# Front items and norms of a Mamba and mixture-of-experts block divided into smaller items, and three loop turns written out

**Profile.** How to read it: one execution, slowest core, us unless ns; L and a number is a source line. 1 busy time by engine, 2 the same in 40 slices (tenths; PEclk the granted TensorE clock), 3 DMA queues, 4 the chain that set the end, 5 groups by cost and what they waited for, 6 DMA issues and landing times. The chain is left out here.

```text
span 1840.9 us, 24162 instructions
## 1 busy us (share of the span) xinstructions
PE 1573.1 (85%) x7088; PEld 1142.4 (62%) x7088; DVE 1276.3 (69%) x2085; ACT 842.0 (46%) x1676; POOL 982.9 (53%) x1048
## 2 busy tenths in 40 slices
PE   6878888777778989898988988999987989868979
PEld 5765556565666655665665655665655656657768
DVE  4536994588868866787758868687657766579531
ACT  4535543455535553455525653355524444345323
POOL 2533675255437654376545755376634666448635
PEclk9989999889899999999999999999997899969989
DMA  7952223332323232232223222242222222225434
GB/s 238 321 169 95 93 79 103 109 98 75 110 80 128 75 100 81 82 133 75 97 88 112 85 76 98 74 146 87 87 85 72 83 96 98 91 66 171 147 99 153
DMA packets 72294, 200.44 MB, mean 109 GB/s; under 512 B 9920, under 2 KB 22432, under 8 KB 71776
## 3 DMA queue, kind: packets, MB, share of 16 engines
q1 hardware_dynamic: 63968, 173.65, 28.4%
q0 software_dynamic: 8192, 25.17, 4.7%
HBM read 173.62 MB, written 23.59 MB: 107 GB/s over the span
## 5 line engine op out<-in xcount | busy, mean ns | idle before, releaser
L695 PE MATMUL gub<-x_hi,wr 128*128 128x512 f32 (+1 forms) x1040 | 430.5, 414 | 81.0 <-DVE hid L1064 71.2
L1349 POOL TENSOR_TENSOR ring<-ring 128x512 f32<-128x512 f32 x192 | 252.8, 1317 | 339.9 <-DVE ring L1229 339.3
L1328 POOL TENSOR_TENSOR hid<-hid,u_sb 128x512 f32<-128x512 f32 (+1 forms) x260 | 288.5, 1109 | 262.0 <-ACT u_sb L928 179.1
L776 PE MATMUL acc<-hid,w_down 128*128 128x512 f32 (+1 forms) x1040 | 410.7, 521 | 3.0 <-POOL hid L1328 1.8
L697 PE MATMUL gub<-x_hi,wr 128*128 128x512 f32 (+1 forms) x1040 | 374.3, 360 | 0.0
L696 PE MATMUL gub<-x_lo,wr 128*128 128x512 f32 (+1 forms) x1040 | 373.6, 359 | 0.0
L1223 DVE TENSOR_TENSOR_SCAN ring<-decays,side 128x512 f32<-128x512 f32 x256 | 310.4, 1213 | 23.9 <-ACT decays L1026 18.8
L928 ACT ACTIVATE u_sb<-gub 128x512 f32<-128x512 f32 (+1 forms) x260 | 132.4, 509 | 351.4 <-PE gub L697 350.5
L938 ACT ACTIVATE hid<-gub 128x256 f32<-128x256 f32 (+1 forms) x324 | 155.9, 483 | 298.1 <-PE gub L697 172.0
L695 PEld LDWEIGHTS gub<-x_hi,wr 128*128 128x128 f32 x1040 | 207.1, 199 | 129.2 <-issue 49.9
L1336 POOL TENSOR_TENSOR hid<-hid,weight 128x512 f32<-128x512 f32 (+1 forms) x240 | 265.9, 1108 | 16.9 <-POOL hid L1328 3.3
(11 more groups left out here) (121 smaller groups left out, 1869.5 us busy)
## 6 DMA issues: line engine op xcount, KB each, us to landing
wr<-w_halves SPq DMA_DIRECT2D x234, 512.0 KB, 3.3
wm_gu<-in_w_mlp POOLq DMA_DIRECT2D x64, 256.0 KB, 3.0
w_halves<-wr SPq DMA_DIRECT2D x26, 512.0 KB, 5.0
wm_down<-in_w_mlp POOLq DMA_DIRECT2D x64, 128.0 KB, 2.6
w_raw<-in_w_gu SPq DMA_DIRECT2D x26, 256.0 KB, 5.2
rows<-parts SPq DMA_DIRECT2D x16, 384.0 KB, 2.3
cst<-rows SPq DMA_DIRECT2D x48, 128.0 KB, 2.6
xin<-in_x SPq DMA_DIRECT2D x8, 256.0 KB, 3.5
```

Source lines behind the costliest of these rows:

```text
L695: mm(out, w[:, 0, half, k, :], x_hi[:, k, a:b], start=(k == 0), stop=False)
L776: last = mm(acc[k][:, a:b], w, h[:, a:b], start=(c == 0), stop=(c == (MLP_CHUNKS if mlp else FFN_CHUNKS) - 1))
L1328: nc.gpsimd.tensor_tensor(h, h, u_sb[c % USLOTS][:, a:b], ALU.mult).then_inc(sem["hidden"], 1)
L1349: add(ysum, ysum, ring[:, u % 3], ALU.add).then_inc(sem["y_sum"], 1)
```

**Starting point.**

- time, median of 3: 1841.88 us (1839.49 to 1848.33)
- profiled execution, its time and its span: 1842.69 us, 1840.9 us
- granted TensorE clock, mean: 0.938
- PE busy, weight loads busy: 1573.1 us (85%), 1142.4 us (62%)
- DVE busy: 1276.3 us (69%)
- ACT busy: 842.0 us (46%)
- POOL busy: 982.9 us (53%)

**Task.**

```python
x = x + 0.5 * ffn(layernorm(x))
x = x + attn(layernorm(x))          # attn: mamba mixer, then MLP
x = x + 0.5 * ffn(layernorm(x))
# ffn: top 6 of 32 sigmoid scores, normalized
act = silu(x @ wg) * (x @ wu)       # wg, wu, wd per expert, 96 wide; shared expert 192 wide
routed = einsum('tef,efd,te->td', act, wd, combine)
# attn
h = rmsnorm(x, ln1_w); h = x + mamba(h)
mlp = (silu(h2 @ gate.T) * (h2 @ up.T)) @ down.T      # h2 = rmsnorm(h, ln2_w), 1024 wide
# mamba
z, xx, B, C, dt = split(h @ in_proj.T)
dt = softplus(dt @ dt_proj + b);  xx = silu(conv1d(xx, 4 taps) + conv_b)
hstate = exp(dt * A) * hstate + (dt * xx) * B         # scan over 256 tokens, 16 states
y = (hstate . C + xx * D) * silu(z);  out = y @ out_proj.T
```

**Modification.** Five items are divided. `x` (projection, padding, a convolution of 8 DVE operations, tanh, product) becomes `x`, two halves `xc`, `xt` and `xm`. `split` (the division of B, C and dt into three bf16 parts) becomes `split`, `sr` and `sl`. `z` becomes `z` and `zm`. The centred norms' `n1` becomes `n1` and `nc`. The operations, their sizes and their counts stay. `front` puts other items between the pieces, and a new function `near` moves a bank's last user ahead where otherwise a third fill of a side bank would come first. The weights by which heavy and light items are merged change, so that all items shift against each other. The times list runs over all steps, so the loop over t = 3, 4, 5 is written out.

```diff
-    "n1c": {"side_filled": 1, "centered": 1, "squared": 1},
+    "n1c": {"side_filled": 1},
+    "nc": {"centered": 1, "squared": 1},
     "n1r": {"squared": 1},
     "n2": {"side_filled": 1, "logged": 1, "rstd": 1},
     "nmc": {"normed": 1},
@@ -92,11 +93,16 @@
     "rt1": {"side_filled": 1, "rt_exp": 1},
     **{f"rq{i}": {"routing": links} for i, links in enumerate(ROUTE)},
     "rt2": {"side_filled": 1, "comb_ready": 1},
-    "z": {"side_filled": 1, "z_tanh": 1, "z_done": 1},
-    "x": {"side_filled": 1, "x_padded": 1, "conv": 2 * TAPS, "x_tanh": 1, "x_done": 1},
-
-    **{f"split_{half}": {"side_filled": 1, "part_hi": 2, "part_rest": 1, "part_mid": 1, "part_lo": 1,
-                         "spread": 16, f"stacked_{half}": 16 * PARTS} for half in (0, 1)},
+    "z": {"side_filled": 1, "z_tanh": 1},
+    "zm": {"z_done": 1},
+    "x": {"side_filled": 1, "x_padded": 1},
+    "xc": {"conv": TAPS},
+    "xt": {"x_tanh": 1},
+    "xm": {"x_done": 1},
+
+    "split": {"side_filled": 1, "part_hi": 2},
+    "sr": {"part_rest": 1, "part_mid": 1},
+    **{f"sl_{half}": {"part_lo": 1, "spread": 16, f"stacked_{half}": 16 * PARTS} for half in (0, 1)},
...
 def norm(which):
-    return [("n1", which), ("n2", which), ("nm", which)]
+    centred = [] if which[:3] == "rms" else [("nc", which)]
+    return [("n1", which)] + centred + [("n2", which), ("nm", which)]
...
 def front(half, when):
 
+
     if half:
-        return [("b_rest",)] + [(k, 1, when) for k in ("x", "dt")] + [("split", 2, when)] + [
-            (k, 1, when) for k in ("sp", "z", "sp_dt", "sp_x", "y0")]
-    return [("split", 0, when), ("x", 0, when), ("dt", 0, when), ("split", 1, when)] + [
-        (k, 0, when) for k in ("sp", "z", "sp_dt", "sp_x", "y0")]
+        return [("b_rest",), ("x", 1, when), ("dt", 1, when), ("xc", 1, when, 0), ("xc", 1, when, 1),
+                ("xt", 1, when), ("sp", 1, when), ("xm", 1, when), ("split", 2, when), ("sr", 2, when),
+                ("sp_dt", 1, when), ("sl", 2, when), ("z", 1, when), ("zm", 1, when), ("sp_x", 1, when),
+                ("y0", 1, when)]
+    return [("split", 0, when), ("sr", 0, when), ("x", 0, when), ("sl", 0, when), ("xc", 0, when, 0),
+            ("dt", 0, when), ("xc", 0, when, 1), ("xt", 0, when), ("sp", 0, when), ("xm", 0, when),
+            ("split", 1, when), ("sr", 1, when), ("sp_dt", 0, when), ("sl", 1, when), ("z", 0, when),
+            ("zm", 0, when), ("sp_x", 0, when), ("y0", 0, when)]
...
+FILLS = ("n1", "n2", "rt1", "rt2", "z", "x", "split", "dt", "ub", "unit", "outp")
+ENDS = {"ub": "unit", "z": "zm", "split": "sr", "n1": "nc"}
+
+
+def near(items):
+
+    out, done, open_for = [], set(), {}
+
+    def emit(it):
+        if it in done:
+            return
+        fills = it[0] in FILLS and kind_of(it) != "n1r"
+        if fills:
+            for end in [e for e, n in open_for.items() if n >= SIDES - 1 and e != it]:
+                emit(end)
+            for end in open_for:
+                open_for[end] += 1
+        open_for.pop(it, None)
+        done.add(it)
+        out.append(it)
+        if fills and it[0] in ENDS:
+            open_for[(ENDS[it[0]],) + it[1:]] = 0
+
+    for it in items:
+        emit(it)
+    return out
...
-    out = after(out, turn, *turns)
+    out = near(after(out, turn, *turns))
...
-WEIGHT = {"n1": 1, "n2": 1, "nm": 1, "rq": 0.75, "split": 2, "x": 4.5, "z": 1, "dt": 0.5, "sp": 1.7, "sp_dt": 1.7,
-          "sp_x": 0.9, "y0": 0.6, "ub": 2, "unit": 2, ("unit", UNITS - 1): 8, "rt1": 1, "yz": 0.4,
+WEIGHT = {"n1": 0.5, "nc": 0.7, "n2": 0.5, "nm": 1, "rq": 0.75, "split": 0.5, "sr": 0.9, "sl": 0.9, "x": 0.5, "xc": 1.6,
+          "xm": 0.7, "z": 0.5, "zm": 0.7, "dt": 0.5, "sp": 1.6, "sp_dt": 1.6, "sp_x": 0.9, "y0": 0.6,
+          "ub": 2, "unit": 2, ("unit", UNITS - 1): 8, "rt1": 1, "yz": 0.4,
           ("yz", JC - 1): 3, "outp": 3, ("n1", "rms2"): 3, ("n2", "rms2"): 3, ("nm", "rms2"): 2,
-          ("n1", "lnO"): 3, ("n2", "lnO"): 3, ("nm", "lnO"): 2, ("n1", "rmsO"): 3, ("n2", "rmsO"): 3,
-          ("nm", "rmsO"): 2, ("split", 0, "own"): 3, ("x", 0, "own"): 6, ("dt", 0, "own"): 3,
-          ("split", 1, "own"): 3, ("sp", 0, "own"): 4, ("z", 0, "own"): 3,
-          "g": 1.3, "u": 1.3, "down": 1.7, "gum": 1.7, "cmb": 0.2}
-SPACE = {"n1": 3, "n2": 3, "nm": 2, "rq": 0.75, "split": 4, "x": 5, "z": 2, "dt": 2, "sp": 2, "sp_dt": 2,
-         "sp_x": 1, "y0": 1, "ub": 2, "unit": 2, "rt1": 2, "yz": 0.1}
+          "g": 1.3, "u": 1.3, "down": 1.7, "gum": 1.7, "cmb": 0.2,
+          **{(k, w): x for w in ("lnO", "rmsO") for k, x in (("n1", 2), ("nc", 2), ("n2", 3), ("nm", 2))},
+          **{(k, i, "own"): x for k, i, x in (("split", 0, 2), ("x", 0, 2), ("sr", 0, 2), ("dt", 0, 2), ("xt", 0, 2),
+                                              ("split", 1, 2), ("sr", 1, 2), ("z", 0, 2), ("sp", 0, 2))}}
+SPACE = {"n1": 1.4, "nc": 2, "n2": 3, "nm": 2, "rq": 0.75, "split": 1.4, "sr": 2, "sl": 2, "x": 2, "xc": 2, "xt": 2,
+         "xm": 2, "z": 1.4, "zm": 2, "dt": 2, "sp": 2, "sp_dt": 2, "sp_x": 1, "y0": 1, "ub": 2, "unit": 2, "rt1": 2,
+         "yz": 0.1}
...
-    times = [-1, 0, 1, 2, 3] + list(range(BATCH - 2, BATCH + 2))
+    times = list(range(-1, BATCH + 2))
     steps = [items_of(t) for t in times]
-    LOOP = times.index(3)
-    TURNS = BATCH - 2 - 3
+    LOOP, TURNS = None, 1
...
                     A(xpad[:, :, TAPS - 1:], pair(s.side_of(it)), ACT.Copy).then_inc(sem["x_padded"], 1)
-                    act.wait_ge(sem["conv"], s.count("conv", it, 2 * TAPS))
+                elif kind == "xt":
+                    act.wait_ge(sem["conv"], s.count("conv", ("xc",) + it[1:] + (1,), TAPS))
...
+                elif kind == "sr":
+                    n = 1 if it[1] == 0 else 2
+                    act.wait_ge(sem["part_rest"], s.count("part_rest", it, 1))
+                    A(parts[:, 1, 0:n, :], tmp[:, 0:n, :], ACT.Copy).then_inc(sem["part_mid"], 1)
...
-                elif kind == "x":
-                    dve.wait_ge(sem["x_padded"], s.count("x_padded", it, 1))
+                elif kind == "xc":
+                    dve.wait_ge(sem["x_padded"], s.count("x_padded", ("x",) + it[1:3], 1))
                     if (least := s.count("y_gated", it, 0)) is not None:
                         dve.wait_ge(sem["y_gated"], least)
-                    for k in range(TAPS):
+                    for k in range(TAPS // 2 * it[3], TAPS // 2 * (it[3] + 1)):
...
-                    dve.wait_ge(sem["x_tanh"], s.count("x_tanh", it, 1))
+                elif kind == "xm":
+                    dve.wait_ge(sem["x_tanh"], s.count("x_tanh", ("xt",) + it[1:], 1))
...
+                elif kind == "sl":
+                    n = 1 if it[1] == 0 else 2
+                    dve.wait_ge(sem["part_mid"], s.count("part_mid", ("sr",) + it[1:], 1))
                     v.tensor_tensor(parts[:, 2, 0:n, :], tmp[:, 0:n, :], parts[:, 1, 0:n, :],
```

More of the change, by code:

```diff
@@ L133, in kind_of @@
         return f"{item[0][:2]}{item[1] % MSLOTS}"
-    if item[0] == "split":
-        return f"split_{item[1] // 2}"
+    if item[0] == "sl":
+        return f"sl_{item[1] // 2}"
     if item[0] == "unit":
@@ L196, in items_of @@
     if t == 0:
-        ln1 = ln1[:1] + [("load", 1)] + ln1[1:] + norm("ln1b") + routing("f2")
+        ln1 = ln1[:2] + [("load", 1)] + ln1[2:] + norm("ln1b") + routing("f2")
     ahead = [(k, c) for c in range(MSLOTS) for k in ("mgn", "mdn")] if 0 <= t + 1 - 2 < BATCH else []
@@ L225, in items_of @@
         assert at(("shift",)) < at(("n1", "lnA")) and at(("ub", UNITS // 2)) < at(("split", 0, "next"))
-        assert at(("yz", 1)) < min(at(("x", 0, "next")), at(("z", 0, "next")))
+        assert at(("yz", 1)) < min(at(("xc", 0, "next", 0)), at(("z", 0, "next")))
     if ln2:
@@ L309, in ffn_items @@
     return out + ([("end", "f2a"), ("store_own",)] if t >= BATCH - 1 else [])
-LAG = {"n1": 0, "n2": 0, "nm": 3, "rq": 0, "split": 0, "x": 0, "z": 1, "dt": 0, "sp": 1, "sp_dt": 0,
-       "sp_x": 0, "y0": 0, "ub": 0, "unit": 1, "rt1": 0, "outp": 4,
+LAG = {"n1": 0, "nc": 0, "n2": 0, "nm": 3, "rq": 0, "split": 0, "sr": 0, "sl": 0, "x": 0, "xc": 0, "xt": 0,
+       "xm": 0, "z": 0, "zm": 0, "dt": 0, "sp": 1, "sp_dt": 0, "sp_x": 0, "y0": 0, "ub": 0, "unit": 1, "rt1": 0, "outp": 4,
        "r0": 0, "yz": 0}
@@ L345 @@
              "z": [("z_done", 1)], "x": [("x_padded", 1)],
-             "split_0": [("part_rest", 1)], "split_1": [("part_rest", 1)],
+             "split": [("part_rest", 1)],
              "dt": [("dt_pre", 4)], "ub": [("scanned", 1)],
@@ L352 @@
 }
-ENDED_BY = {"g": "by_g", "ub": "unit"}
+ENDED_BY = {"g": "by_g", "ub": "unit", "z": "zm", "split": "sr", "n1": "nc"}
 BANKS = {"side": SIDES, "gub": GUBS}
@@ L592, in do @@
                     if it[1]:
-                        sp.wait_ge(sem["centered"], s.count("centered", ("n1", "ln1"), 1))
+                        sp.wait_ge(sem["centered"], s.count("centered", ("nc", "ln1"), 1))
```

(58 more changed lines are left out.)

**Effect.** The edit saved 2.7% of the run time.

The changed kernel takes 1794.59 us (median of 4, 1790.86 to 1800.03) against 1840.68 us of the kernel before beside it (1837.87 to 1848.33): a ratio of 0.9733, 95% interval 0.9708 to 0.9759. It is 2.7% faster. The profiled execution took 1797.3 us, its span is 1795.5 us. Its mean granted clock is 0.947, against 0.938 before.

What follows compares the result with a forecast made beforehand. The prediction took TensorE to bound the kernel, with its idle time to be won. Gains of 24 us (x), 10 (norms) and 3 (loop), less 12 for side banks, made 25 us less: 1817 us, 1782 to 1850 in 8 of 10 cases.

Steps and rivals of the forecast that it cites:

- TensorE bounds the kernel, and its idle time ends on VectorE by order, not load: TensorE busy in 85% of the span; its idle time mostly ends on VectorE, only 69% busy, late by order.
- The convolution in one piece is the main cost: In x, ScalarE waits 3.44 us for VectorE's convolution, then TensorE 2.94 us; dividing wins half of 2.94 for 16 items, 24 us.
- The norms give 10 us: Centred norms: ScalarE loses 48.4 us in 16 squares waiting for a centring; an estimated fifth is won, 10 us.
- The written-out loop gives at most 3.6 us: Loop over t = 3, 4, 5: writing it out takes at most TensorE's 3.6 us issue wait at L826, counted as 3 us.
- Longer-held side banks: Divided items hold side banks over other items' work; TensorE's 61.7 us wait for scans grows by a fifth, 12 us.
- the rival case: Side banks the tighter limit: scan waits grow two thirds, 41 us, against 27 us won, 1856 us; no separate chance given.
- The sum, 25 us to 1817 us: Whole kernel: all terms together 25 us less, 1817 us, 1782 to 1850 us in 8 of 10 cases.
- Idle time is the only thing to win: TensorE: without changing its work, only its idle time, some 268 us, can be won.

**Why the prediction named the right way and missed the size.**

**The main cause is the divided split item.** Split takes a projection out of PSUM as three bf16 parts: ScalarE copies the high part, VectorE subtracts, ScalarE copies the middle part, VectorE subtracts again. VectorE works in order, so in the kernel before it stood still until ScalarE's answer came, and the scans and the gating of FFN chunks stood behind it. With split alone made whole again, the changed kernel took 1851.6 us (ratio 1.0022 to the kernel before): the whole gain was lost. With split alone divided, and x, z and norms whole, it took 1800.2 us (0.9771, interval 0.9725 to 0.9817), about 86% of the gain. Both kernels have the written-out loop and the new weights, so these do not give the gain without the divided split; whether the divided split gives it without them was not run. VectorE's idle time before the two subtractions was 65.5 us in the kernel before, 12.4 us in the changed one, 62.6 us with split whole and 13.3 us with only split divided. In TensorE's waits, making split whole in the changed kernel added 31 us before the scans' PSUM banks (50.8 to 82.1 us) and 11 us before the chunks' banks, called gub (44.8 to 55.6 us).

One place of the second kind in the timeline of the kernel before shows how the stall reaches TensorE:

```profile
884.89 0.60 ACT L938 ACTIVATE hid<-gub 128x512 f32<-128x512 f32 x1 [1.10 <-PE gub L697]
...
885.90 0.69 DVE L1214 TENSOR_TENSOR side<-dtx,side 128x512 f32<-128x512 f32 x1 [0.29 <-PE side L870]
...
887.42 1.89 PE L843 MATMUL side<-rn,w_in 128*128 128x256 f32 x8
...
889.42 0.66 ACT L994 ACTIVATE parts<-side 128x256 bf16<-128x256 f32 x2 [0.58 <-PE side L843]
...
890.11 0.69 DVE L1176 TENSOR_TENSOR tmp<-side,parts 128x512 f32<-128x512 f32 x1 [3.52 <-ACT parts L994]
...
891.50 0.69 DVE L1179 TENSOR_TENSOR parts<-tmp,parts 128x512 bf16<-128x512 f32 x1 [0.70 <-ACT parts L996]
...
892.11 0.68 DVE L1064 SCALAR_TENSOR_TENSOR hid<-hid,gub 128x512 f32<-128x512 f32 x1
...
892.84 0.50 PE L695 MATMUL gub<-x_hi,wr 128*128 128x512 f32 x1 [1.72 <-DVE hid L1064]
```

The tanh of a chunk ended at 885.49 us, so its gating could have run at 886.59 us, when VectorE was free. VectorE stood 3.52 and 0.70 us for split's answers instead, gated at 892.11 us, and TensorE waited 1.72 us for the gub bank. Most of the 3.52 us is not ScalarE's work: TensorE's projection for split ran until 889.31 us, and ScalarE itself waited 0.58 us for it. In the changed kernel the two subtractions at this item stand at 880.52 and 887.87 us with other work between them and no idle time before either.

Step by step:

- *TensorE bounds the kernel, and its idle time ends on VectorE by order, not load.* Right. VectorE's busy time did not fall (1276.3 to 1288.6 us), and TensorE's wait for gated chunks fell from 71.2 to 44.8 us. The Trainium skill, page "Trainium Architecture — The Big Picture", section "Inside one NeuronCore", says that each engine has its own instruction stream and that they meet only at semaphores. The trace above agrees: a ready chunk stood for 5.5 us behind split in VectorE's stream, and VectorE was idle for 4.2 us of them.
- *The convolution in one piece is the main cost; dividing x gives half of 2.94 us in each of 16 items, 24 us.* This is the step that failed. With x whole in the changed kernel it took 1791.2 us against 1794.6 us: dividing x gives nothing. ScalarE's wait for the convolution went back from 17.7 to 63.2 us and the time did not rise. VectorE's own idle time in x went back as well, from 2.1 to 34.5 us. Against it, VectorE's busy time was 11.4 us longer with x divided (1288.6 against 1277.2 us): the convolution's six later operations took 62.4 us divided and 40.3 us whole. TensorE's named waits were the same, 234.3 and 234.9 us. Why the divided operations take longer, and why 34.5 us of idle time in x cost nothing, is not shown. The single place from which the prediction took the cost, a 2.94 us wait of TensorE behind a convolution, was real, and no measure of what the item costs.
- *The divided split has no term in the sum.* This is where the missing gain was. The idle time before VectorE's subtractions stood in the trace of before, 50.5 and 15.0 us, and the prediction looked at ScalarE's waits in the divided items, not at VectorE's. With split alone whole again the kernel lost 53 us. That the idle time is what costs them is argued: it goes and comes with the gain at split, yet x has 34.5 us of it that cost nothing.
- *The norms give 10 us.* Z and centred norms together were worth 16 us (1809.5 us with both whole); the share of the norms is not separated. VectorE's stall at z, 16.3 us before and 0.2 after, speaks for z, which the sum left out; that is argued, not shown. With x whole as well, z and norms together were worth 9 us (1800.2 against 1791.2 us, by their ratios).
- *The written-out loop gives at most 3.6 us.* By itself it gave none (1841.9 us, ratio 0.9989, 0.9965 to 1.0013). In the changed kernel the loop costs 16 us (1810.8 us with it). At the one turn's end looked at it costs TensorE 2.1 us (4.9 against 2.8 us from the last six matmuls to the next step); if the others are like it, an estimate, that is about 6 us in three turns. The other 10 us are not explained, nor why the loop is free beside whole items.
- *Longer-held side banks (the PSUM banks of the light items) cost 12 us, or 41 us in the rival case.* Half of the 12 us came, and at other places. The wait forecast to grow, TensorE's for a scan's bank at one operand of a scan unit, fell from 61.7 to 18.1 us; at the other operand it rose from 15.0 to 32.7 us. Over all side banks TensorE's waits rose by 5 us, from 170.4 to 175.8 us, while those for the chunks' banks fell by 30 us, from 86.3 to 56.1 us. That the longer hold is the cause of the 5 us is not shown. The rival's sum set 27 us against its 41 us and called them the dividing alone; they are the 24 us of x and the 3 us of the loop, and the norms' 10 us are missing.
- *The sum, 25 us to 1817 us, within 1782 to 1850 us.* The time lay in the range; the gain was 46 us (2.67%), nearly twice the forecast. 24 us were counted for a part that gives none, and 53 us not counted. The two errors hid each other in part, so that the time fell into the range is luck.
- *Idle time is the only thing to win.* A third term was missed: 16 of the 45 us by which the span shrank are busy time of TensorE, with the same 7088 matmuls. The mean granted clock rose from 0.938 to 0.947. Busy time times clock is 1475.6 us before and 1474.3 us after, so the work in clocks is the same and runs at a higher granted clock. It is more than one execution's chance: the four executions of the changed kernel had 0.944 to 0.947, fourteen of the kernel before 0.931 to 0.942.

**What to carry to other kernels.**

For an item in which two engines answer each other, look at the idle time of the engine that the bottleneck waits for, before each of its operations in that item. Here that view would have named split, with 65.5 us. It finds candidates and does not price them: 65.5 us at split were worth 53 us, 34.4 us in x nothing. The waits of a third engine, here 60.5 us of ScalarE for the convolution, are a worse guide still. Where several parts change at once, put each back alone: here one of the five divided items carried about 86% of the gain.

**What the hardware showed that was not expected.**

TensorE ran at a higher granted clock in the changed kernel, and that is a third of the gain in the profiled executions (16 of 45 us). Over six of these kernels, busy time and clock go opposite ways: 1573.1 us at 0.938 (before), 1579.6 at 0.935 (loop written out alone), 1579.2 at 0.937 (split whole), 1556.8 at 0.947 (changed), 1550.4 at 0.952 (only split divided), 1548.5 at 0.953 (z and norms whole). The products lie between 1474 and 1480 us. What raised the clock is open. The total of TensorE's idle time does not order the kernels: it was 254.4 us at 0.953 with z and norms whole and 238.7 us at 0.947 in the changed kernel, 260.2 us at 0.935 with the loop written out alone and 267.8 us at 0.938 before.

Two windows of the kernel before, at a drop of the clock (window, length, then busy us and instructions of PE, PEld, DVE, ACT and POOL, granted clock, DMA share, GB/s):

```profile
1405.00:1435.00 30.00, 17.93 (x55) 11.54 (x54) 20.86 (x47) 11.51 (x18) 10.88 (x18) 0.52 0.20 62
1435.00:1510.00 75.00, 73.34 (x300) 48.16 (x298) 53.70 (x69) 37.93 (x72) 54.18 (x44) 0.99 0.31 103
```

In the 30 us in which TensorE was busy for only 17.93 us the granted clock was 0.52, close to the lower of its two levels (1.2 of 2.4 GHz); in the 75 us behind it, busy for 73.34 us, it was 0.99. The changed kernel has the same drop, 0.57 in 30 us with TensorE busy for 14.63 us, so this one is not where its clock was won. The Trainium skill, page "TensorE: Matmul & The Clock Gate", section "What's actually happening", says that the throttled state is the default and activity releases it. These windows agree, 0.52 in the stretch with long gaps and 0.99 in the busy one.
